# Scores in two halves, a new order of all five engines, new PSUM banks and a fourth buffer for x

## The diff under test

- `scores` takes a half `h`. The first half waits for the halo and the two banks, issues the mask and the matmuls of the first four pairs of heads; the second issues the rest. Each has a semaphore of its own. The half of q or k that ScalarE places next waits for the half of the scores that read it. `row_max` waits for both.
- In the first block TensorE runs nine operations between the two halves. In the second they stand together for tile 0 and apart for the others.
- All five engines have a new order in both blocks; each step spans more stages (11 and 4 instead of 6 and 3).
- The ring of the rounded x (`x_hi`, `x_lo`) has four buffers instead of three, every result has a new PSUM bank, and the splitting of the next layer's weights has new places.
- No arithmetic is changed, and the number of instructions that compute stays the same.

The diff, cut; the parts left out are the rest of the orders of the second block, its banks, and the queue of DMA issues:

```diff
-X_RING = 3
+X_RING = 4
...
-        s_done, pv_done = (sem(s) for s in ("s_done", "pv_done"))
+        s_done = [sem(f"s_done{h}") for h in range(2)]
+        pv_done = sem("pv_done")
...
-        STAGES = 6
-        LAYER_STAGES = 3
-        SPLIT_LAG = 1
-        CHUNKS_AT = {4 + k: (k,) for k in range(W_CHUNKS)}
-        PART_CHUNKS = [(0, 1), (2, 3), (4,), (5,)]
+        STAGES = 11
+        LAYER_STAGES = 4
+        CHUNKS_AT = {1 + k: (k,) for k in range(W_CHUNKS)}
...
-        BANKS = [[Banks(qk=[5, 4, 3, 7], v=[2, 4], q=[1, 0], k=[5, 0], s=[3, 0], p=[1, 4],
-                        o=[2, 6], y=5, mean=6, var=6, spread=6, gate=1, up=0, down=2)],
...
+        BANKS = [[Banks(qk=[0, 4, 7, 2], v=[1, 3], q=[6, 1], k=[5, 4], s=[5, 6], p=[2, 1], o=[0, 3], y=0, mean=7, var=7, spread=3, gate=1, up=5, down=3)],
...
+        X_LAST_USE = [[v_done[1]], [v_done[1], v_done[1], v_done[1], v_done[1]]]
...
-            def scores(b):
-                if not b.first:
-                    pe.wait_ge(halo_done, b.n - b.L + 1)
-                for h in range(HALVES):
-                    done(pe, qt_done[h], b)
-                    done(pe, kt_done[h], b)
-                out = [take_bank(pe, b.bank.s[i], (sub_done[i], b.n + 2)) for i in range(2)]
-                which = 0 if b.first else 1 if b.t % 2 else 1 + b.t // 2
-                for i in range(2):
-                    rows = slice(DH * i, DH * (i + 1))
-                    nc.tensor.matmul(out[i][:, :].rearrange("p (j k) -> p j k", k=P), spreadb[rows, :],
-                                     maskb[rows, which, :].unsqueeze(1).broadcast_to([DH, PPH, P]),
-                                     start=True, stop=False, skip_group_check=True)
-                for j, u, wl, s, i in itertools.product(range(PPH), range(2), range(2), range(2), range(2)):
+            def scores(b, h):
+                out = [banks[b.bank.s[i]] for i in range(2)]
+                if h == 0:
+                    if not b.first:
+                        pe.wait_ge(halo_done, b.n - b.L + 1)
+                    for i in range(2):
+                        take_bank(pe, b.bank.s[i], (sub_done[i], b.n + 2))
+                done(pe, qt_done[h], b)
+                done(pe, kt_done[h], b)
+                if h == 0:
+                    which = 0 if b.first else 1 if b.t % 2 else 1 + b.t // 2
+                    for i in range(2):
+                        rows = slice(DH * i, DH * (i + 1))
+                        nc.tensor.matmul(out[i][:, :].rearrange("p (j k) -> p j k", k=P), spreadb[rows, :],
+                                         maskb[rows, which, :].unsqueeze(1).broadcast_to([DH, PPH, P]),
+                                         start=True, stop=False, skip_group_check=True)
+                half = range(h * PPH // HALVES, (h + 1) * PPH // HALVES)
+                for j, u, wl, s, i in itertools.product(half, range(2), range(2), range(2), range(2)):
                     rows, pr, w = slice(DH * i, DH * (i + 1)), 2 * j + s, 2 * u + wl
                     place = WINDOW * (2 * wl + s)
                     last = nc.tensor.matmul(
                         out[i][place:place + WINDOW, j * P + u * 64:j * P + u * 64 + 64],
                         qT[rows, pr, WINDOW * w:WINDOW * (w + 1)], kT[rows, pr, WINDOW * w:WINDOW * w + 64],
                         start=False, stop=(j == PPH - 1 and u == 1), skip_group_check=True)
-                last.then_inc(s_done, 1)
+                last.then_inc(s_done[h], 1)
...
             def full_step(at):
-                run(at[1], project_qk, 2)
-                run(at[2], transpose_k, 1)
-                run(at[4], mean)
-                run(at[3], project_v, 1)
-                run(at[2], transpose_k, 0)
-                run(at[3], project_v, 0)
-                run(at[2], transpose_q, 1)
-                run(at[4], variance)
-                run(at[3], transpose_p, 1)
-                run(at[3], transpose_p, 0)
-                run(at[2], scores)
-                run(at[4], spread)
-                run(at[0], project_qk, 0)
-                run(at[0], project_qk, 1)
-                run(at[4], ffn_gate)
-                run(at[3], p_times_v)
-                run(at[0], project_qk, 3)
-                run(at[4], ffn_up)
-                run(at[3], project_out)
-                run(at[4], ffn_down)
-                run(at[1], transpose_q, 0)
+                run(at[5], scores, 0)
+                run(at[5], transpose_q, 1)
+                run(at[8], ffn_down)
+                run(at[7], variance)
+                run(at[3], project_qk, 0)
+                run(at[5], transpose_k, 1)
+                run(at[6], transpose_p, 1)
+                run(at[3], project_qk, 2)
+                run(at[6], transpose_p, 0)
+                run(at[7], spread)
+                run(at[5], scores, 1)
+                run(at[3], project_qk, 1)
+                run(at[3], project_qk, 3)
+                run(at[7], ffn_gate)
+                run(at[6], p_times_v)
+                run(at[5], project_v, 0)
+                run(at[7], ffn_up)
+                run(at[4], transpose_q, 0)
+                run(at[6], project_out)
+                run(at[4], transpose_k, 0)
+                run(at[5], project_v, 1)
+                run(at[6], mean)
...
             def layer_step(at):
-                run(at[1][1], project_qk, 0)
-                run(at[2][2], spread)
-                run(at[1][1], project_qk, 2)
-                run(at[1][1], project_qk, 1)
-                run(at[1][0], transpose_q, 0)
-                run(at[2][2], ffn_gate)
-                run(at[2][3], p_times_v)
-                run(at[2][2], ffn_up)
-                run(at[1][1], project_qk, 3)
-                run(at[1][0], transpose_q, 1)
-                run(at[1][0], transpose_k, 0)
-                run(at[2][3], project_out)
-                run(at[1][0], transpose_k, 1)
...
+                run(at[3][2], p_times_v)
+                run(at[3][3], project_v, 0)
+                run(at[3][1], ffn_down)
+                run(at[3][2], project_out)
+                run(at[3][3], project_v, 1)
+                run(at[2][1], project_qk, 0)
+                run(at[3][2], mean)
+                run(at[2][1], project_qk, 1)
+                run(at[3][3], transpose_p, 1)
+                run(at[3][2], variance)
+                run(at[2][1], project_qk, 3)
+                run(at[3][3], transpose_p, 0)
+                run(at[3][2], spread)
+                run(at[2][1], project_qk, 2)
+                run(at[3][2], ffn_gate)
+                run(at[3][2], ffn_up)
+                run(at[3][3], p_times_v)
+                run(at[2][0], transpose_q, 1)
+                run(at[2][0], transpose_k, 0)
+                run(at[2][0], transpose_q, 0)
+                run(at[3][2], ffn_down)
+                run(at[2][0], transpose_k, 1)
+                run(at[2][0], scores, 0)
+                run(at[2][0], scores, 1)
...
             def place_q(b, h):
                 done(act, tq_done[h], b)
-                before(act, s_done, b)
+                before(act, s_done[h], b)
...
             def full_step(at):
-                run(at[5], place_o)
-                run(at[4], exponentials, 1)
-                run(at[4], exponentials, 0)
-                run(at[3], halo)
-                run(at[3], place_q, 0)
-                run(at[2], squares, 2)
-                run(at[3], place_k, 1)
-                run(at[2], squares, 3)
-                run(at[4], place_v, 1)
-                run(at[5], ln_squares)
-                run(at[3], place_k, 0)
-                run(at[4], place_v, 0)
-                run(at[3], place_q, 1)
-                run(at[4], place_p, 1)
-                run(at[4], place_p, 0)
-                run(at[2], log_sums)
-                run(at[2], first_guess)
-                run(at[1], squares, 0)
-                run(at[1], squares, 1)
-                run(at[5], gelu)
+                run(at[2], place_q, 1)
+                run(at[0], squares, 0)
+                run(at[2], place_k, 1)
+                run(at[3], place_p, 1)
+                run(at[3], place_p, 0)
+                run(at[0], squares, 2)
+                run(at[0], squares, 1)
+                run(at[4], gelu)
+                run(at[1], halo)
+                run(at[0], squares, 3)
+                run(at[3], place_o)
+                run(at[2], exponentials, 1)
+                run(at[2], exponentials, 0)
+                run(at[1], place_q, 0)
+                run(at[1], place_k, 0)
+                run(at[2], place_v, 0)
+                run(at[2], place_v, 1)
+                run(at[3], ln_squares)
+                run(at[0], log_sums)
+                run(at[0], first_guess)
...
             def row_max(c, h):
-                done(dve, s_done, c)
+                for half in range(HALVES):
+                    done(dve, s_done[half], c)
...
             def full_step(s, at):
-                run(at[4], add_attention)
```

(316 more changed lines are left out.)

391 lines of the change are left out of this document (92 added, 299 removed).

## The computation

```python
def _L0_ffn_ref(x, ...):                  # DEPTH = 6 layers
    for i in range(DEPTH):
        x = attn_layer(shift_tokens(x), Wqkv[i], q_scale[i], k_scale[i], Wo[i]) + x
        x = ffn_layer(shift_tokens(x), ln_g[i], ln_b[i], W1[i], b1[i], W2[i], b2[i]) + x
    return x
# attn_layer: 16 heads of 64; q and k l2-normalised, scaled, rotated (xpos);
#   window of 32 tokens, each window sees itself and the one before; softmax; @ Wo
# ffn_layer: layernorm, @ W1 + b1, a * gelu(gate), @ W2 + b2 (hidden 341)
x = x + 0.5 * _L0_ffn_ref(_layernorm(x), ...)
x = x + _L0_attn_ref(_layernorm(x), ...)  # one head of 128, causal over 2048 tokens
x = x + 0.5 * _L0_ffn_ref(_layernorm(x), ...)
```

## Where the time went without the edit

| | |
|---|---|
| Median of 3 runs | 2204.91 us (2202.18 to 2213.4) |
| Profiled execution: span of the slowest core, core 5 | 2199.0 us (the 8 cores: 2173.9 to 2199.0) |
| TensorE matmul busy | 2008.7 us, 91% of the span, 32725 matmuls |
| VectorE busy | 1816.4 us, 83% |
| GpSimd busy | 1727.6 us, 79% |
| ScalarE busy | 1680.0 us, 76% |
| Mean granted TensorE clock, core 5 | 0.959 |

### Profiler output for the unedited kernel

One profiled execution on the slowest core, in us unless ns is written; L12 is line 12 of the kernel. 1 busy time (PEld: TensorE's weight loads), 2 busy tenths in 40 slices (PEclk: granted clock), 3 DMA queues, 4 the chain that ended last, 5 costly groups with the idle time before them and its releaser, 6 DMA issues. The chain is left out here.

```text
span 2199.0 us, 88365 instructions; the slowest of 8 cores (2173.9 to 2199.0 us)
## 1 busy us (share of the span) xinstructions
PE 2008.7 (91%) x32725; PEld 1708.4 (78%) x32725; DVE 1816.4 (83%) x4311; ACT 1680.0 (76%) x3203; POOL 1727.6 (79%) x2187
## 2 busy tenths in 40 slices
PE   4899999999999999999999999999987878998887
PEld 3688888888888888888888788888874567776676
DVE  6799989889989889998999899899943478877765
ACT  1688888888888888888888889888862356776665
POOL 4898888888889888898889888898840188888664
PEclk7999999999999999999999999999996889999999
DMA  5112112121121211212111211112110011112111
GB/s 157 33 44 69 44 41 65 39 67 44 43 61 40 75 40 40 65 41 70 46 50 51 72 43 48 54 43 71 38 40 15 0 50 54 50 58 75 38 42 30
DMA packets 68921, 112.52 MB, mean 51 GB/s; under 512 B 9898, under 2 KB 39218, under 8 KB 66835
## 3 DMA queue, kind: packets, MB, share of 16 engines
q1 hardware_dynamic: 68500, 106.86, 16.5%
HBM read 46.93 MB, written 0.13 MB: 21 GB/s over the span
## 5 line engine op out<-in xcount | busy, mean ns | idle before, releaser
L1145 POOL TENSOR_TENSOR qk<-raw,scratch 128x512 f32<-128x512 f32 x468 | 589.9, 1279 | 24.9 <-DVE scratch L869 12.3
L1184 POOL TENSOR_TENSOR qk<-qk,inv 128x512 f32<-128x512 f32 x468 | 475.6, 1046 | 1.5 <-POOL inv L1172 1.0
L596 ACT ACTIVATE scratch<-bank 128x512 f32<-128x512 f32 x468 | 280.2, 600 | 154.5 <-PE bank L335 129.5
L869 DVE TENSOR_TENSOR scratch<-bank,tab 128x256 f32<-128x256 f32 x936 | 343.1, 412 | 66.1 <-POOL qk L1145 53.6
L333 PE MATMUL bank<-w_hi,x_hi 128*128 128x512 f32 x702 | 338.5, 482 | 31.1 <-POOL x_lo L1137 17.9
L1190 POOL TENSOR_TENSOR scratch<-scratch,rinv 128x512 f32<-128x512 f32 x234 | 240.0, 1045 | 107.1 <-DVE rinv L900 107.1
L859 DVE TENSOR_TENSOR raw<-bank,tab 128x512 f32<-128x512 f32 x468 | 317.0, 679 | 6.3 <-issue 4.2
L878 DVE TENSOR_REDUCE sums<-scratch 128x8 f32<-128x512 f32 x468 | 314.6, 676 | 3.7 <-ACT scratch L596 3.6
L345 PE MATMUL bank<-identf,qk 128*128 128x128 f32 x1872 | 283.4, 277 | 24.1 <-POOL qk L1184 16.8
L585 ACT ACT_TABLE_LOAD x224 | 287.4, 1283 | 6.4 <-issue 2.3
L654 ACT ACTIVATE pT<-bank 64x512 f32<-64x512 f32 x468 | 278.2, 594 | 16.6 <-PE bank L345 11.1
(11 more groups left out here) (121 smaller groups left out, 3838.9 us busy)
## 6 DMA issues: line engine op xcount, KB each, us to landing
v_area<-v_area SPq DMA_DIRECT2D x234, 192.0 KB, 2.5
wraw<-w_qkv_dram SPq DMA_DIRECT2D x12, 1536.0 KB, 6.9
v_area<-v_area SPq DMA_DIRECT2D x105, 128.0 KB, 2.4
trig_sb<-trig_dram SPq DMA_DIRECT2D x96, 128.0 KB, 2.4
wo<-w_o_dram SPq DMA_DIRECT2D x12, 512.0 KB, 4.7
w<-w_dram SPq DMA_DIRECT2D x12, 341.0 KB
w<-w_dram SPq DMA_DIRECT2D x12, 128.0 KB
xm<-x_t_dram SPq DMA_DIRECT2D x1, 1024.0 KB, 4.8
```

The lines of the kernel that those rows point to most:

```text
L869: last = nc.vector.tensor_tensor(heads(sinp[:, i, :])[:, :, o * half:(o + 1) * half], heads(banks[a.bank.qk[i]][:, :])[:, :, (1 - o) * hal ...
L1145: nc.gpsimd.tensor_tensor(qk[:, i, :], cosp[:, i, :], sinp[:, i, :], ALU.add).then_inc(rope_done[i], 1)
L1184: nc.gpsimd.tensor_tensor(heads(qk[:, i, :]), heads(qk[:, i, :]), per_head(rnorm[:, i, :]), ALU.mult).then_inc(norm_done[i], 1)
```

## Measured

The kernel after takes 2116.34 us (median of 4 runs, 2114.74 to 2117.52) against 2209.15 us of the kernel before beside it.

The account below looks back on a forecast made before the run. The prediction took TensorE to bound the kernel in the first block, with work in the second waiting on other engines. From 2204.9 us it took 27 us and 3 us, giving 2175 us, range 2135 to 2225 us.

Parts of the forecast that it names:

- that term: First block, scores: 13 unexplained TensorE stalls, about 33 us in 1300 or 40 us over 96 steps; 25 to 30 us saved.
- the discount for the halves: First block, scores: splitting into 64 matmuls at a time removes most, not all, of 40 us; 25 to 30 us taken.
- the rest of the order even: First block: more TensorE work between gate and down product, less between output projection and mean; called even, no us counted.
- The second block: Second block: order new throughout, 51.6 us of TensorE idle time to win or lose; 3 us taken off.
- The feared other side: First block, output projection to variance: TensorE waits 0.5 us more in 96 steps, stalls stay; about 2250 us; slower overall 0.23.

## Looking back

### Why the prediction was wrong

**What held.** The prediction said that TensorE bounds the first block, that no arithmetic goes, and that what can be won is idle time and lower clock, the largest part of it at the long run of score matmuls. Measured, the first block fell from 1549.0 to 1479.6 us on the median core, TensorE's idle time in 700 us of it from 26.1 to 0.9 us, and the time at the lower clock level from 17.1 to 0.0 us. Forecast for that block were 27 us.

**The main cause of the 3.9%** (some 86 us) is that TensorE no longer waits for its own code inside the run of 128 score matmuls. In the kernel before, 124 of the 126 waits of over 0.3 us at these runs stood at a 16 KB packet of code; in the kernel after, 381 half runs met a packet and none waited. With the change otherwise kept, but the two halves joined and one projection moved so that TensorE waited for no other engine, the kernel took 2168.09 us instead of 2116.34: 52 us, 48 of them in the first block, net of the dearer start of a second half. Joined without that move it took 2187.62 us, as a transpose then also waited 0.34 us a step for ScalarE.

**First step that failed, the size of that term.** The prediction counted 13 waits of 1.75 us with 0.8 us of lower clock behind each, 40 us over the 96 steps, and took 25 to 30 us of it for the first block. Two things made it small. The idle time in the profile's groups (22.7 us in 1300) is less than what was lost: from the start of the scores to the start of the next group, 79 steps of the same core lost 0.40 us each, 31 us in 1300, and the groups behind lost another 0.24 us, about 61 us over 95 steps of that core. And the discount for the halves had no ground, as none of the 381 waited more than 0.3 us. Against that stands the second start of a half, 0.17 us a step or 16 us, which the prediction left out.

**Second step that failed, calling the rest of the order even.** The prediction saw more time between gate and down product and less between output projection and mean, and set both to nothing. The waits of TensorE that the order could cover were small in the profile (5.6 us for VectorE's `hidden` ahead of the down product, 8.2 us for GpSimd's normalised probabilities, in 1200 us), but with the slower start behind them they cost 0.34 and 0.13 us in the average step, some 45 us over the block. After, both are 0.0 us, and TensorE never waited at the mean. Of those 45 us, the new order with the halves joined and no such waits kept 21.5 us in the first block: it is 0.04 us a step dearer in its fastest steps, and its code waits grew from 28 to 38 us a core in 1360 us, with more lower clock behind them (23.9 us against 17.1).

**What the order is for.** The old order could not take the split. With the halves around the transposes of the probabilities it took 2317.78 us, as the first half waited 1.1 us a step for ScalarE; with the first half at its old place and the second behind the spread and one projection 2222.94 us, as VectorE's `row_max` and what stood behind it came late; the kernel before took some 2200 us beside them. Moving only `ffn_down` behind one transpose, to cover its 0.3 us, made the kernel 2.9% slower, since the transpose then waited 1.0 us for GpSimd. So the split and the room for it belong together; which of the many places of the new order are needed for that stays open. What the new banks are worth was not measured either, and in the first block not every result has a new one: the gate product stays in bank 1 and the first half of k in bank 5.

**The second block** was forecast as 3 us less and took 4.1 us more on the median core (372.4 to 376.5 us). Filling the pipeline (5.6 us) and the stretch between the blocks (4.7 us) gave what was not in the sum. The cause of these three was read from the starts of the steps alone and not tested.

**The feared other side** (about 2250 us, by waits between output projection and variance) did not come: TensorE has no such wait in the profile after.

### What to carry to other kernels

Where TensorE is busy for 96% of a stretch and shows a few long waits without a semaphore beside runs of many tiny matmuls, look for code packets at those moments. Split the run and put several us of large matmuls between the parts (here mostly 4.3 and 9.7 us stood between half runs; with about 1.1 us between, a third of the halves with a code packet 0.3 to 1.5 us ahead of them still waited). Price a wait from start to start over many steps, with the slower groups behind it, and not by the idle column. In a pipeline of five engines with fixed orders a move that covers one wait can open a larger one, so check what each engine does at the place before moving, and judge a split only in an order that has room for it.

### What the runs showed of the hardware

- Code for TensorE comes in 16 KB packets that take about 1.0 to 1.1 us each in the median, and it can be too late: waits of up to 3.4 us at runs of 256 instructions in 1.41 us, none over 0.3 us at runs of 128 in 0.79 us with 2.8 us or more of other matmuls between (mostly 4.3 or 9.7 us).
- A wait for code outlasts the packet. Of 916 waits of over 0.5 us without a semaphore, in eight kernels, 873 ended 2.1 to 3.1 us after a packet's start. That fits the distances above, as 4.3 us cover such a span and 1.1 us do not, but the distance alone was not varied in one order.
- The loss is no constant of the run: it was 28 us a core in the old order and 38 us in the new one with the halves joined and no other waits, over the same 1360 us; why it grew was not tested.
- A wait of TensorE costs more than its idle time. With the halves joined, the fastest steps took 15.89 us where a transpose waited 0.34 us for ScalarE, and 15.34 us where one projection moved ahead of it covered that wait: 0.55 us for 0.34 us of idle time.
- Matmul busy at 699.06 of 700 us goes with a weight-load busy share of 88% (613.07 us). The Trainium skill, in "Perfetto Trace Analysis", section "Identifying the Most-Contended Engine", says that matmul busy share is no good measure of how close a kernel is to its limit. In that window the two shares differ by 12 points; which of them is nearer the truth no run here shows.
